# Second attention: the scores of both heads of a batch in one run, alternating between the halves of the array rows

## The edit

`scores` is called once for both heads of a batch. It waits for all exponentials of earlier units, issues the four products in the order token tile 0 head 0, tile 0 head 1, tile 1 head 0, tile 1 head 1, and raises the semaphore by two after the last. In the slots the call stands behind `turn_probs`, and in odd slots alone.

```diff
-            def scores(p, s, b, hh):
+            def scores(p, s, b):
                 u = UP * p + s
                 pe.wait_ge(qk_rdy, 4 * (p + s // UP) + b + 1)
-                wait(pe, exp_rdy, u - 1)
-                hs = slice(hh * HD, (hh + 1) * HD)
-                for t in range(TB):
-                    last = mm(PS[:, s % 2, t * N:(t + 1) * N], qT[hs, b, t * P:(t + 1) * P], kT[hs, b, :],
-                              start=True, stop=True)
-                last.then_inc(s_mm, 1)
+                wait(pe, exp_rdy, u)
+                for t in range(TB):
+                    for hh in range(2):
+                        hs = slice(hh * HD, (hh + 1) * HD)
+                        last = mm(PS[:, hh, t * N:(t + 1) * N], qT[hs, b, t * P:(t + 1) * P], kT[hs, b, :],
+                                  start=True, stop=True)
+                last.then_inc(s_mm, 2)
...
-                if u >= 0:
-                    pe.wait_ge(v_copied, u + 1)
-                    scores(-1, u + UP, u // 2, u % 2)
+                if u >= 0 and u % 2 == 0:
+                    pe.wait_ge(v_copied, u + 2)
+                    scores(-1, u + UP, u // 2)
...
             def slot_(p, s):
-                if has_unit(p, s + 1):
-                    scores(p, s + 1, (s + 1) % UP // 2, (s + 1) % 2)
                 if has_unit(p, s):
                     turn_probs(p, s)
+                if s % 2 and has_unit(p, s + 1):
+                    scores(p, s + 1, (s + 1) % UP // 2)
```

## The computation

```python
h = _ln(x, ln1_g, ln1_b) + shift
qkv = (h @ Wqkv.T).reshape(b, n, 3, H, HD)                     # b = 4, n = 256, H = 16, HD = 64
q = _ln(qkv[:, :, 0].transpose(0, 2, 1, 3), qn_g, qn_b)
k = _ln(qkv[:, :, 1].transpose(0, 2, 1, 3), kn_g, kn_b)
v = qkv[:, :, 2].transpose(0, 2, 1, 3)
scores = jnp.einsum('bhnd,bhmd->bhnm', q, k) / jnp.sqrt(jnp.float32(HD))
attn = jax.nn.softmax(scores, axis=-1)
o = jnp.einsum('bhnm,bhmd->bhnd', attn, v)
o = o.transpose(0, 2, 1, 3).reshape(b, n, H * HD)
x = x + o @ Wout.T
```

## The kernel as it stood

| | us |
|---|---|
| median of 3 runs | 344.82 (344.56 to 345.72) |
| span of the profiled execution | 344.8 |
| TensorE matmuls busy in it | 297.9 (86%) |
| VectorE busy in it | 235.9 (68%) |
| ScalarE busy in it | 209.1 (61%) |
| GpSimd busy in it | 137.3 (40%) |

### Profiler output for the unedited kernel

How to read it: one execution, slowest core, us unless ns; L and a number is a source line. 1 busy time by engine, 2 the same in 40 slices (tenths; PEclk the granted TensorE clock), 3 DMA queues, 4 the chain that set the end, 5 groups by cost and what they waited for, 6 DMA issues and landing times.

```text
span 344.8 us, 7920 instructions
## 1 busy us (share of the span) xinstructions
PE 297.9 (86%) x2700; PEld 246.1 (71%) x2700; DVE 235.9 (68%) x660; ACT 209.1 (61%) x537; POOL 137.3 (40%) x133
## 2 busy tenths in 40 slices
PE   1887996689999999999999999999999600599995
PEld 1666894457888888888878888878889500469994
DVE  3498867624888787888888888888642899741333
ACT  0547745553888888888888878788631230056541
POOL 3441633501666666667575757666200230000000
PEclk9999998555999999999999999999999755598999
DMA  7930060000000000000000000000000000000001
GB/s 224 412 161 3 0 245 0 0 0 3 1 3 0 0 0 0 0 0 0 0 0 0 0 0 0 2 2 1 2 3 2 0 0 1 0 2 2 0 2 61
DMA packets 4900, 9.74 MB, mean 28 GB/s; under 512 B 912, under 2 KB 3856, under 8 KB 4496
## 3 DMA queue, kind: packets, MB, share of 16 engines
q1 hardware_dynamic: 3872, 8.99, 7.1%
q10 hardware_dynamic: 1008, 0.49, 0.5%
HBM read 8.96 MB, written 0.52 MB: 27 GB/s over the span
## 4 chain that ended last, share of the span: by engine, by line
PE 79%; DVE 14%; ACT 3%; DMA 1%; issue 1%; ACTq 0%; DVEq 0%
PE banks L631 21%; PE banks L669 11%; PE banks L691 7%; PE banks L655 6%; PE banks L679 4%; PE banks L417 4%; PE banks L659 3%; DVE ge L1224 3%; PE banks L496 3%; PE banks L473 2%; PE banks L507 2%; PE banks L607 2%; PE banks L703 2%; PE banks L515 2%; PE banks L617 2%; DMA cols_sb<-in_cols 1%
## 5 line engine op out<-in xcount | busy, mean ns | idle before, releaser
L631 PE MATMUL banks<-kT,qT 64*128 64x256 f32 x256 | 75.9, 419 | 1.5 <-ACT kT L853 1.5
L867 ACT ACTIVATE pT<-banks 128x512 f16<-128x512 f32 x64 | 38.2, 598 | 34.2 <-PE banks L669 34.2
L393 POOL TENSOR_TENSOR qk_rs<-qk_var,mhalf 128x8 f32<-128x8 f32 x28 | 45.8, 1637 | 28.2 <-DVE qk_var L1116 28.2
L844 ACT ACTIVATE pr<-banks,nm 128x256 f32<-128x256 f32 x128 | 53.4, 473 | 1.8 <-DVE nm L1087 1.8
L631 PEld LDWEIGHTS banks<-kT,qT 64*128 64x128 f32 x256 | 44.8, 194 | 13.1 <-issue 2.7
L1087 DVE TENSOR_REDUCE nm<-banks 128x2 f32<-128x512 f32 x64 | 44.0, 687 | 12.1 <-PE banks L631 11.1
L391 POOL TENSOR_TENSOR qk_sq<-qk_raw 128x512 f32<-128x512 f32 x28 | 29.2, 1041 | 39.6 <-ACT vv L836 39.6
L1094 DVE TENSOR_TENSOR pT<-banks,pT 128x512 f16<-128x512 f32 x64 | 43.6, 681 | 0.0
L669 PEld LDWEIGHTS banks<-c,pr 128*128 128x128 f32 x256 | 27.7, 144 | 21.9 <-issue 19.8
L669 PE MATMUL banks<-c,pr 128*128 128x128 f32 x256 | 43.3, 293 | 0.0
L655 PE MATMUL banks<-wqkv,h 128*128 (+1 forms) x192 | 34.0, 290 | 3.6 <-DVE h L1081 3.6
(11 more groups left out here) (190 smaller groups left out, 538.3 us busy)
## 6 DMA issues: line engine op xcount, KB each, us to landing
fc_sb<-in_fc SPq DMA_DIRECT2D x2, 2048.0 KB, 10.5
fc_sb<-in_wqkv SPq DMA_DIRECT2D x1, 1536.0 KB, 9.0
x_out<-in_x SPq DMA_DIRECT2D x4, 128.0 KB, 4.1
w_sb<-in_mlp_w SPq DMA_DIRECT2D x2, 256.0 KB, 9.0
wout_sb<-in_wout SPq DMA_DIRECT2D x1, 512.0 KB, 9.1
b_sb<-in_b2s SPq DMA_DIRECT2D x1, 512.0 KB, 9.1
out<-x_out SPq DMA_DIRECT2D x2, 256.0 KB, 2.5
film_sb<-in_film_w ACTq DMA_DIRECT2D x2, 128.0 KB, 3.7
```

The lines of the kernel that those rows point to most:

```text
L393: nc.gpsimd.tensor_tensor(qk_rs[:, :], qk_var[:, :], mhalf[:, :], ALU.pow).then_inc(rs1_rdy, 1)
L631: last = mm(PS[:, s % 2, t * N:(t + 1) * N], qT[hs, b, t * P:(t + 1) * P], kT[hs, b, :], start=True, stop=True)
L844: last = av(pr[:, s % 2, t, :], PS[:, s % 2, t * N:(t + 1) * N], ACT.Exp, bias=nm[:, s % 2, t:t + 1])
L867: av(pT[:, s % 2, 0, :, :], PS[:, 2 + s % 2, :].rearrange("p (m n) -> p m n", n=N), ACT.Copy).then_inc(ph_rdy, 1)
```

## Timing with the edit

Run time went up by 5.7%.

The changed kernel takes 364.61 us (362.63 to 366.21, 4 runs) against 344.69 us for the kernel before on the same chip. The ratio is 1.0567, 95% interval 1.0525 to 1.0608. The medians differ by 19.9 us. The profiled execution has a span of 362.6 us, 17.8 us more than that of before.

What follows compares the result with a forecast made beforehand. The prediction took a chain closing once per pair of units, with TensorE waiting, as the bound: 7.0 us per round against 5.67, about 1.3 more, over 28 rounds about +36 us, giving 381 us, range 362 to 400.

Steps and rivals of the forecast that it cites:

- That TensorE gets less to do and that this is not what counts: Score stretch: TensorE, the bound before, loses 0.85 us of work per pair of units but then waits; each pair about 1.3 us longer.
- How much the halves of the array overlap: Paired scores on TensorE: partial overlap, 1.41 us for both heads instead of 2.26, five quarters of one unit's 1.13.
- The other terms of the sum: Round's terms besides the scores: 3.24 between exponentials, odd exponentials 0.83, turn 0.49, gap 0.16, row maximum 0.69, handovers about 0.2 us.
- The time between the even and the odd exponentials: On ScalarE, from the even to the odd unit's exponentials, with copies of q, k, v and the output between: 3.24 us.
- Handovers between engines: Signals passed between engines within one round: about 0.2 us in total.
- the step from the turn's start to the scores' start: Odd unit's turn of the probabilities, until the next work on TensorE: 0.49 us.
- the sum of 7.0 us for a round: Closed chain from even exponentials to the next even exponentials, once per pair of units: 7.0 us, against 5.67 before.
- The path of the chain: Even exponentials, ScalarE's copies, odd exponentials, odd turn, both heads' scores, row maximum, next even exponentials: 7.0 us.
- The number of rounds and the ends: Seven fully loaded head pairs times four batches: 28 rounds, about +36 us; last head pair nearly unchanged.
- The other side: Score stretch: queues absorb the waits, TensorE stays the bound, 28 times 0.85 us saved, about 321 us; chance of faster 0.08.
- The clock: TensorE's granted clock, 1.00 before, might fall in its new waits and add time; no size, range reaches further up.
- no overlap of the halves: Paired scores on TensorE: without any overlap of the array's halves, rounds would be 0.85 us longer still.

## Review

### Why the kernel got slower, and what the prediction had right and wrong

**The main cause.** Before, the scores of each unit went into a PSUM bank of their own while the unit ahead of it, in the other bank, was still in its exponentials or its turn. The change fills both banks in one run, and that run can't start before the odd unit's exponentials are done. So a chain closes on itself once per pair of units: scores, the rest of TensorE's odd slot, ScalarE's copies of q, k, v and the output, the odd unit's exponentials, the turn of its probabilities, the next scores. The trace shows one such round as 6.42 us where TensorE's own work had made 5.67; 27 rounds give 20.5 us of added time, and the start and the end take 1.1 of it back. The medians differ by 19.9 us.

The experiments tie it to this chain. An extra 0.4 us copy on ScalarE in each round brought the kernel to 373.83 us between the two units' exponentials, and left it at 363.22 us ahead of them, beside 364.61 us without it. Holding head 1's products until head 0's were done lengthened the run by 1.18 us and, at the full clock, the round by as much, although TensorE had idled about 1.3 us per round; the kernel took 422.29 us, some 25 of them by a clock that fell and by its last units. With the scores moved back ahead of the turn the changed kernel still took 358.95 us, so the place is the smaller part of its loss. The place is not harmless by itself: the kernel before, with each unit's scores moved behind the turn and nothing merged, took 383.85 us, as there too the scores lose their lead over the exponentials.

**That TensorE gets less to do and that this is not what counts.** Right. The prediction expected TensorE, busy for 164 of 164 us, to turn from the bound into an engine that waits; it is busy for 129.90 of 164 us now.

**How much the halves of the array overlap.** Too cautious. The prediction estimated five quarters of one unit's time, 1.41 us, for the scores of both heads. They take 1.13 us, the time of one, so the overlap is complete; with the gap to the row maximum the step from the scores' start to the row maximum's is 1.18 us, where 1.57 was summed. This is the largest mis-sized term, 0.39 us per round.

**The other terms of the sum.** The time between the even and the odd exponentials was taken over from one round of before as 3.24 us (3.17 in the mean of 27) and is 3.00: the copy of q and k starts 0.09 us sooner after the even exponentials, and the step from the output copy to the high halves is 0.27 us in place of 0.39. Handovers between engines were put at 0.2 us and are 0.09. Against that the odd exponentials take 0.05 us more (0.88 in place of 0.83), and the step from the turn's start to the scores' start 0.10 more (0.59 in place of 0.49). Together the sum of 7.0 us for a round was 0.6 us too long: 0.39, 0.24 and 0.11 too much, 0.15 too little. That is 16 us over 27 rounds, about the distance from 381 to 364.6.

**The path of the chain.** Named only in part. The prediction led it from the scores through the row maximum and the even exponentials to ScalarE's copies. The chain that ended last leads through TensorE's other work of the odd slot, the turns of q and k and of the output, the values and the projections; ScalarE's copies wait for the last of it and start 0.08 us after the even exponentials end. That the two branches are so nearly equal here is luck, and so the sum came out alike. With head 1's products held back and a separate, earlier signal for the even row maximum, the round still grew by all that the run of scores grew.

**The number of rounds and the ends.** 28 rounds were assumed and 27 can be read; the last pair of heads was expected nearly unchanged and gained 1.4 us; the first units, from the first scores to unit 4, gained 0.8 us, which was not in the sum; and the part behind the attention's last unit took 1.1 us more.

**The other side.** That queues absorb the waits and TensorE stays the bound, with 321 us, did not happen. With both banks filled in one run there is no room to compute ahead. Whether a third bank would give that room back was not tried.

**The clock.** The range allowed for a clock that falls in TensorE's waits. In the changed kernel it stayed at 1.00 from 104 to 268 us. It did fall when head 1's products were held until head 0's were done. For that case, no overlap of the halves, the range was too narrow from the start: 28 rounds that are 0.85 us longer add 24 us to 381, and its upper end was 400.

### What to carry to other kernels

A pair of buffers filled in one step is one buffer: before merging two steps of a software pipeline, look for what each buffer's consumer still has to do when the next fill could start, and add up the loop from fill to fill, including what other engines' program orders put between the two consumers. Compare that sum with the busy time per round of the engine that is the bound now; a saving on that engine is worth nothing beyond the point where the loop is longer. Where a loop is suspected, one cheap instruction placed inside and outside of it shows which places cost and which are free.

### What the runs showed of the hardware

Float32 products on 64 rows of the array ran fully beside products on the other 64 rows: eight instructions took 1.13 us, as four on one half had taken, and 2.31 us when the second four were held until the first were done. The Trainium skill, "TensorEngine Tiling (Array Packing)", section "Key Properties", says that different tiles can run weight loads and matmuls in parallel; this trace agrees.

The overlap did not need alternation. With all four instructions of one head ahead of the other head's four in the program, the run took 1.14 us, with two instructions under way from the start, where one head alone had one. The records do not say which head an instruction belongs to; that the second is the other head's is inferred. The Trainium skill, "TensorE: Matmul & The Clock Gate", section "The mechanism", says that matmuls start and end in program order. By that, head 1's first could start only with head 0's last, 0.75 us into the run (by the starts in the records, 186.24 and 186.99), and the run would last about 1.9 us, an estimate from these starts; the measured 1.14 us decides otherwise for two halves of the rows.

With one half at a time, and with waits of 1.3 to 1.4 us for the exponentials in each round, TensorE's granted clock fell from 1.00 to 0.50 (2.4 to 1.2 GHz) for about 3 us in 11 of 27 rounds, and those rounds took 9.0 to 9.2 us where the others took 7.6. With both halves together it stayed at 1.00 through all rounds of the changed kernel, with waits of 1.07 us, and of the kernel with the scores ahead of the turn, with waits of 1.31. With the extra copy between the two units' exponentials the waits were 1.39 us, and the clock fell once, for about 3 us, in a round of 8.13 us. What sets the difference was not tried.
